# A graph network: contiguous one-hot operands, a root product in pieces, and background work beside six units instead of four

## The diff under test

- The one-hots of `prepare` and of the second graph's columns are laid out with slots or tiles innermost, so that matmul operands are contiguous. The operands that VectorE compares with are spread over short runs (8, 6 or 5 equal numbers) so that its innermost step stays 1. The big iota copies of ScalarE go. `offsets` and `earlier_keys` are turned around as well.
- The nodes' one-hot gets 128 columns in place of 125.
- The bias is two one-pass matmuls (high and low part) in place of one in fp32.
- `root(count)` now issues single steps; 60 steps stand in pieces of 4, 1, 10 and 2, and the rest behind the lists. Stores are by half tile and by 112 and 13 partitions.
- Statistics, scales and transposes come before the slots, the lots' totals before the offsets.
- The first unit's target list is spread by a matmul into `list_now`; the lists are stored in the second stage.
- `LEAD` is 6: `places` is cut into `places`, `tiles_once` and `embeddings`, each beside a unit of its own.

```diff
-        offsets = early[0:EC, types * EC:2 * types * EC].rearrange("p (c k) -> p c k", k=types)
+        offsets = early[0:EC, types * EC:2 * types * EC].rearrange("p (k c) -> p k c", c=EC)
-        is_slot = sb("is_slot", [EP, SLOT, chunk], F16)
+        is_slot = sb("is_slot", [EP, chunk, SLOT], F16)
-        is_node = slot_flat[:, 0:2 * NP * group].rearrange("p (b s t) -> p b s t", b=2, t=group)
+        is_node = slot_flat[:, 0:2 * SLOT * group].rearrange("p (b s t) -> p b s t", b=2, t=group)
...
-                then(v.tensor_tensor(is_slot[:], slot_iota[:], slot_of[:, at].unsqueeze(1).broadcast_to([EP, SLOT, chunk]),
-                                     ALU.is_equal))
+                then(v.tensor_tensor(in_runs(is_slot[:], SLOT_RUN),
+                                     by_runs(iota[0:EP, 0:SLOT], SLOT_RUN).unsqueeze(1).broadcast_to(slot_rows),
+                                     slot_of[:, at].unsqueeze(2).broadcast_to(slot_rows), ALU.is_equal))
...
-                t.matmul(out, ones_f[:, 0:NP], bias_row[:, cols], start=True, stop=False)
-                for f in range(fc):
+            done = [0]
+
+            def root(count):
+
+                for i in range(done[0], done[0] + count):
+                    n, f = i // fc, i % fc
...
+                    if f == 0:
+                        if n >= 2:
+                            pe.wait_ge(o_taken, n - 1)
+                        t.matmul(out, one_row[:, 0:NP], bias_hi[:, cols], start=True, stop=False)
+                        t.matmul(out, one_row[:, 0:NP], bias_lo[:, cols], start=False, stop=False)
...
-                        mm = t.matmul(ps_slot[:, i, 0:tiles], at_slot[:, n % 2, i, :, c], is_tile[:, n % 2, :, c],
+                        mm = t.matmul(ps_slot[:, i, 0:tiles], at_slot[:, n % 2, i, c, :], is_tile[:, n % 2, c, :],
...
+            for n in range(EC // chunk):
+                slots(n)
+                root(4)
+            for n in range(tiles // group):
                 counts(n)
+                root(1)
...
-            root(5)
+            root(10)
...
-                if i == 4:
-                    root(7)
+                root(1 if i < 8 else 0)
...
-            root(8)
-            root(9)
+            pe.wait_ge(first_ready, 1)
+            t.matmul(ps_first, ones[:], first_list[:].rearrange("p t s -> p (t s)"), start=True, stop=True)\
+                .then_inc(first_spread, 1)
+            root(2)
+            root(10 * fc - done[0])
...
-LEAD = 4
+LEAD = 6
...
-            for to, count_to, times in ((slot_iota, SLOT, COLUMNS), (tile_iota, tiles2, COLUMNS), (node_iotas, NP, LOTS)):
+            nc.scalar.copy(node_iotas[:], node_iota[:, 0:NP].unsqueeze(2).broadcast_to([SLOT, NP, LOTS])).then_inc(iotas_ready, 1)
...
-            for n, beside in enumerate((keys_of_edges, running_counts, places_by_key, places)):
+            for n, beside in enumerate((keys_of_edges, running_counts, places_by_key, places, tiles_once, embeddings)):
...
-                    mm = t.matmul(ps_b[:, 0:2 * tiles2], is_slot[:, :, c], is_tile[:, :, :, c],
+                    mm = t.matmul(ps_b[:, 0:2 * tiles2], is_slot[:, c, :], is_tile[:, c, :, :],
```

More of the change, by code:

```diff
@@ L1188, in _ @@
             mm.then_inc(tiles_summed, 1)
+            pe.wait_ge(sums_copied, 1)
+            t.matmul(ps_total, tile_sums[:, :, 0], ones[0:EC, 0:2], start=True, stop=True, skip_group_check=True)\
+                .then_inc(totalled, 1)
             for b in range(rank_banks):
@@ L1202, in _ @@
                 .then_inc(lots_summed, 1)
+            pe.wait_ge(offsets_ready, 1)
+            for b in range(rank_banks):
+                t.matmul(ranks(b), ones[0:EC, 0:EP], offsets[:, keys_of(b), :].rearrange("p k c -> p (k c)"),
+                         start=False, stop=False, skip_group_check=True)
             pe.wait_ge(bases_ready, 1)
@@ L1210, in _ @@
                 .then_inc(types_summed, 1)
-            slots(0)
+            pe.wait_ge(placed, 1)
             for f in range(fc):
                 turn(f)
-            slots(1)
-            root(0)
-            slots(2)
-            root(1)
-            root(2)
-            slots(3)
-            root(3)
-            slots(4)
-            counts(0)
-            counts(1)
-            root(4)
-            for n in range(2, tiles // group):
+            for n in range(EC // chunk):
+                slots(n)
+                root(4)
+            for n in range(tiles // group):
                 counts(n)
+                root(1)
             pe.wait_ge(present_ready, 1)
@@ L1341, in column_rows @@
         def column_rows(slots, tiles):
[L1342 to L1343 removed]
+            return (slots[0:EP, 0:SLOT * COLUMNS].rearrange("p (c s) -> p c s", c=COLUMNS),
+                    tiles[0:EP, 0:2 * tiles2 * COLUMNS].rearrange("p (c a t) -> p c a t", a=2, c=COLUMNS))
         first_rows = cnt_flat[:].bitcast(F16)
```

252 lines of the change are left out of this document (143 added, 109 removed).

## The computation

```python
# layer 0a: 34 relations, a mean over the edges of each kind at each target node
seg = edge_type_34 * n + dst
agg = segment_sum(x[src], seg);  cnt = segment_sum(ones, seg)
h1 = einsum('rni,rio->no', agg / max(cnt, 1), W_rel) + x @ W_root + b_rgcn
# layers 0b, 1a, 1b, 3: normalised sums over all edges
out = segment_sum((h @ W)[src] * dinv[src] * dinv[dst], dst) + b
# layers 2.1 to 2.3: as 0a with the 3 relations of edge_type_3
```

## Where the time went without the edit

| | us |
|---|---|
| median of 3 runs | 1918.2 |
| the runs | 1913.0 to 1918.44 |
| the profiled execution, its own time | 1914.25 |
| its span | 1912.6 |
| TensorE busy / weight loads | 1792.1 (94%) / 1594.5 (83%) |
| VectorE / ScalarE / GpSimd busy | 956.0 / 632.5 / 314.7 |
| mean granted clock, share of 2.4 GHz | 0.928 |
| DMA | 226.5 MB, 118 GB/s |

### One profiled run, no edit

The page is one execution under the profiler, slowest core; times in us unless marked ns, Lnnn a source line. Parts: engine busy times, 40 slices in busy tenths (PEclk is TensorE's granted clock), DMA queues, the critical chain, the costliest instruction groups (busy, mean ns, idle before and its releaser), DMA issues. The chain is left out here.

```text
span 1912.6 us, 28877 instructions
## 1 busy us (share of the span) xinstructions
PE 1792.1 (94%) x10081; PEld 1594.5 (83%) x10082; DVE 956.0 (50%) x1439; ACT 632.5 (33%) x853; POOL 314.7 (16%) x277
## 2 busy tenths in 40 slices
PE   5999969999999999999958897999999999899988
PEld 2458668777899999898848897999988999899988
DVE  6313559756667766765445556223333333433363
ACT  3200045534555555565422223122112222222220
POOL 0000036353334444444220000000000000000000
PEclk9765789999999999999978998999998999999999
DMA  3210058655879878998533121222112222132111
GB/s 119 93 36 0 19 168 227 187 160 162 231 201 266 233 213 238 267 283 248 152 67 107 58 64 45 55 69 84 39 33 75 75 74 63 34 96 59 38 50 48
DMA packets 96001, 226.47 MB, mean 118 GB/s; under 512 B 10274, under 2 KB 36116, under 8 KB 95940
## 3 DMA queue, kind: packets, MB, share of 16 engines
q1 hardware_dynamic: 72951, 153.22, 25.4%
q0 software_dynamic: 19104, 70.00, 15.8%
q10 hardware_dynamic: 3885, 2.41, 0.4%
HBM read 186.23 MB, written 39.36 MB: 118 GB/s over the span
## 5 line engine op out<-in xcount | busy, mean ns | idle before, releaser
L521 PE MATMUL layers_ps_o<-layers_w_hi,layers_g_hi 128*125 128x384 f32 (+1 forms) x1040 | 360.8, 347 | 4.2 <-DVE layers_w_lo L387 4.2
L522 PE MATMUL layers_ps_o<-layers_w_lo,layers_g_hi 128*125 128x384 f32 (+1 forms) x1040 | 360.4, 347 | 0.0
L523 PE MATMUL layers_ps_o<-layers_w_hi,layers_g_lo 128*125 128x384 f32 (+1 forms) x1040 | 359.9, 346 | 0.0
L1955 PE MATMUL l_means_ps<-l_means_w_hi,l_means_g_hi 128*128 128x512 f32 (+1 forms) x912 | 239.6, 344 | 7.1 <-DVE l_means_g_lo L1813 7.1
L1955 PE MATMUL l_means_ps<-l_means_w_hi,l_means_g_lo 128*128 128x512 f32 (+1 forms) x912 | 236.4, 340 | 0.0
L1955 PE MATMUL l_means_ps<-l_means_w_lo,l_means_g_hi 128*128 128x512 f32 (+1 forms) x912 | 235.4, 340 | 0.0
L1602 ACT CAST l_means_w_hi<-w_raw 128x768 fp32r<-128x768 f32 x204 | 170.3, 838 | 196.3 <-PE l_means_ps L1955 184.8
L1802 DVE TENSOR_TENSOR l_means_w_lo<-w_raw,l_means_w_hi 128x768 fp32r<-128x768 f32 x204 | 187.0, 949 | 75.4 <-ACT l_means_w_hi L1602 57.9
L548 PE MATMUL layers_ps_g<-a,h_hi 125*128 125x316 f32 x840 | 197.1, 317 | 28.4 <-DVE h_lo L158 12.2
L521 PEld LDWEIGHTS layers_ps_o<-layers_w_hi,layers_g_hi 128*125 128x125 f32 x1040 | 193.8, 186 | 11.2 <-issue 5.9
L523 PEld LDWEIGHTS layers_ps_o<-layers_w_hi,layers_g_lo 128*125 128x125 f32 x1040 | 193.7, 186 | 5.3
(11 more groups left out here) (305 smaller groups left out, 2234.5 us busy)
## 6 DMA issues: line engine op xcount, KB each, us to landing
w_raw<-in_L_gnn_W_rel SPq DMA_DIRECT2D x204, 384.0 KB, 7.4
layers_w_raw<-in_L_gnn_w_rel SPq DMA_DIRECT2D x39, 384.0 KB, 3.3
layers_w_raw<-in_L_gnn_w_rel SPq DMA_DIRECT2D x21, 448.0 KB, 4.1
layers_a_raw<-adj SPq DMA_DIRECT2D x9, 769.0 KB
layers_w_raw<-in_L_gnn_W SPq DMA_DIRECT2D x18, 384.0 KB, 5.4
l_means_list_now<-targets SPq DMA_DIRECT2D x34, 192.0 KB
layers_w_raw<-in_L_gnn_w_root SPq DMA_DIRECT2D x13, 384.0 KB, 3.9
layers_w_raw<-in_L_gnn_w_root SPq DMA_DIRECT2D x7, 448.0 KB, 6.2
```

Of the source, the lines that this page charges most:

```text
L521: t.matmul(out, g_hi[:, f, rows], w_hi[:, f, cols], start=(f == 0), stop=False)
L522: t.matmul(out, g_hi[:, f, rows], w_lo[:, f, cols], start=False, stop=False)
L523: mm = t.matmul(out, g_lo[:, f, rows], w_hi[:, f, cols], start=False, stop=(f == fc - 1))
L1955: mm = t.matmul(ps_y[j][:, o0:o1], g[:, f, at], w[:, f, o0:o1], start=(f == 0 and opens and g is g_hi and w is w_hi), stop=(f == fc - 1 an ...
```

## A guess before measuring

TensorE's own order of work was taken to bound the kernel nearly throughout. First stage 74 us plus means stage 42 made 116 off 1914.25, 1798, plus half the median's 4 us excess: 1800 us; own range 1776 to 1820, 8 in 10 1774 to 1838.

## On the chip

Change in run time: -7.0%.

The changed kernel takes 1781.8 us (median of 4 runs, 1780.5 to 1782.7), the kernel before 1915.6 in the same runs: ratio 0.9302, 95% interval 0.9281 to 0.9323. The forecast was 1800 us. Its mechanism held, and the gain is a seventh larger than the sum said: the two profiled spans differ by 132.5 us, where 116 were forecast.

What follows compares the result with a forecast made beforehand.

Steps and rivals of the forecast that it cites:

- Slots: First stage, 170 slot matmuls: contiguous operands take them from 58.3 us to 20, gain 38 (30 to 43).
- rival 3: Slot and column matmuls: the stride isn't the price, so they stay as they are; 1875 us, chance 7%.
- Counts: First stage, 186 count matmuls: 128 weight columns take them from 40.4 us to 12, gain 28 (0 if padding does nothing).
- Root: First stage, the same 60 root steps: high clock among dense chunks and low clock for single steps nearly cancel; 3 us charged.
- Gaps: First stage: a root piece covers the 4.6 us wait before the counts, but none stands before the inversion; net 0.
- First unit: Means stage start: the target list is already in place, so TensorE starts about 3.2 us earlier (2 to 3.8).
- Column groups: Means stage: 85 column matmuls save 28 us and the matmuls after each group 4; 30 of 32 taken (22 to 34).
- Lead units: Means stage: fewer iota copies and three separate pieces remove TensorE's 2.88 us wait at 350.35; 4.5 us, at least 2.9.
- Second pass: Second pass: matmuls fall from 7.6 us to 2.0, VectorE's chain gets 1.2 us longer; gain 4.4 (3 to 5.6).
- the low clock: First stage: the clock stays low, roots 16 us more, slots 6, bias 1.4; 1824 us, chance 14%.
- rivals 2 and 4: For 2, see rival 2; 4: VectorE pays per run in the three chunk operations, kernel slower than before, chance 3%.
- rival 2: Runs of 8 cost VectorE its packed rate: five chunks 20 us more, second pass 5 more; 1825 us, chance 8%.

Runs made afterwards that it cites:

- stride_scan: Changed kernel with the second graph's 17 column matmuls reading the same one-hots at moving steps 2, 4, 8, 17 and stationary step 17; 1796.2 us in its only run.
- pad_only: Kernel before the change with one edit, the nodes' one-hot of the count matmuls at 128 columns in place of 125; 1887.7 us, ratio 0.9849.
- dense_roots: Changed kernel without the single root steps beside the counts (6) and the inversion (8), which stand behind the lists instead; 1775.8 us, ratio 0.9262.
- store_whole: Changed kernel with each half tile of the root product stored in one transfer of 125 partitions, not 112 and 13; 1785.6 us in two runs.
- runs1: Changed kernel with SLOT_RUN = 1 and TILE_RUN = 1 in place of 8 and 6, in both graphs; 1822.2 us in its one run.

## Review

### Why the prediction was right, and where its sizes were off

- **Slots**: term 38, measured 58.2 - 17.1 = 41.1 (busy time). The 17 us worked out from the earlier trace rows was right; the 3 us added for exposed weight loads was not needed. `stride_scan` confirms the moving step as the price, which rival 3 denied.
- **Counts**: term 28, measured 40.4 - 12.1 = 28.3, confirmed alone by `pad_only`. That is the fast weight load of the Trainium skill (TensorE: Matmul & The Clock Gate, Weight-path perf modes), on with 128 weight columns that aren't fp32: the trace agrees, 12.0 us for 186 matmuls in place of 40.4.
- **Bias**: term 9, measured 7.2 from start to start. Two of the ten pairs, one in the counts and one in the inversion, run low, 0.93 us in place of 0.54.
- **Transposes**: 5.3, all gained.
- **Root**: charged 3, and it gained 2.7 (its steps, each up to the start or the wait behind it, sum to 56.5 before, 53.8 after). Mis-sized, with the wrong sign: the roots beside strided chunks had begun low (6.3 to 6.9 us), and in the dense chunks they run high. Of the 14 single steps beside the counts and the inversion 11 run low as foreseen, 1.42 us each; the first beside the counts and the first two in the inversion take 0.75 to 0.88. `dense_roots` shows that the 14 cost about 6 us where they stand.
- **Later start**: charged 4, measured 2.6.
- **Gaps**: this is the step that failed, "Net 0". TensorE's waits between the first chunk and the last root fell from 8.4 to 3.1 us: the one before the counts from 4.63 to 1.33, the one at L1230 (0.57) and the five in the inversion (1.5) to nothing. I had set the cover by root pieces against a new wait behind the whole sums, where no root seemed to stand any more. That was misread: the line `root(6)` there meant the seventh half before and means six steps now, so the wait did not come. A slip beside it: a contiguous chunk is 34 x 0.087 = 3.0 us by the prediction's own price, not 3.2 (2.8 measured); it changes no term.
- **End**: term 1, measured 3.3. `store_whole` gives the split 1.1 of it.
- The eight terms above sum to 90.6 us in place of 74, and the first three lines of the table, up to the store's 3.3 us, give 92.7; the last 2 us are edges between groups. No single cause makes the surplus: roots 5.7, gaps 5.3, slots 3, end 2.
- **First unit**: term 3.2, measured 2.9 (255.66 - 247.74 = 7.9 us from the stage's first instruction before, 159.99 - 155.01 = 5.0 now).
- **Column groups**: term 30, 34 measured: five units lie 44.2 us over plain ones before and 10.2 after, waits aside. Matmuls slowed behind a group are nearly gone with the slow group.
- **Lead units**: term 4.5. The 2.9 us wait, which stands in TensorE's unit 4, went, and unit 3 lost another 1.8 us. Its wait beside `places_by_key`, one unit and not two ahead of the other, fell from 4.0 to 3.5. Then the sum lacked the wait for code, 4.8 us, and two short waits without a releaser grew by 1.2. Units 0 to 32 thus gave 32.8 in place of 34.5.
- **Second pass**: term 4.4, measured 3.1. Its 17 column matmuls take 3.2 us, not the 2.0 taken for them: they follow a wait of 5.1 us and run at a granted clock of 0.56. This wait, for VectorE's chain, was 3.6 us before.
- **Rivals**: the low clock came in the counts and the inversion, in the first chunk and in the steps behind short matmuls, not in the dense chunks behind it. The runs keep VectorE's rate (1.27 us, before 1.36), which rules out rivals 2 and 4; `runs1` shows what rival 2 would have cost, 21 us in the first stage. On the 4-byte rule (the Trainium skill, VectorE: DVE Perf Modes, Mode 2x_1P), the runs of 5 stand in this row:

```profile
10.83 1.96 DVE L986 TENSOR_TENSOR prep_early<-prep_early,prep_tile_sums 85x2890 f16<-85x2890 f16 x1
```

  The runs of 8 work at 2176 / 1.27 = 1.71 numbers per ns, by which 2890 take 1.69 us; runs of 5 cost 0.3 us over that, not the 1.7 at most that the prediction had worked out from the rule.

The time is in the forecast's own range, 1776 to 1820. The causes of the three large terms, slots, counts and column groups, are shown by runs of their own. In the total, errors of both signs met: 16.6 us too little in the first stage, and against it 4.8 us of a wait that the sum lacked.

### What to carry to other kernels

Divide a matmul group's busy time by its moving columns before looking at anything else: a price per column that is the same at both clocks is the operand's layout, and of a matmul's two operands it is the moving one that has to be contiguous. Pad fp16 weights to 128 columns when many short matmuls use them. Keep long matmuls together and away from thin ones: each block behind thin matmuls pays once for the low clock, so a few large blocks are better than many steps, unless they cover a wait. When a slow group becomes quick, ask what it hid, loads of code included.

### What had not been expected of the hardware

- The moving operand's price over its step: 0.11, 0.21, 0.42, 0.43 us for 240 fp16 columns at steps 2, 4, 8, 17 at the high clock, against 0.10 contiguous; 0.19, 0.21 and 0.42 at steps 2, 4 and 8 at the low one. A stationary operand with step 17 costs nothing in either stage.
- A wait of 3.9 to 5.7 us in ten traces, bound to where the code lies, when TensorE leaves a loop, which 128 instructions ahead of it moved to the end of another loop.
- Comparisons in runs of 8 are no slower than with all operands spread in full, 1.27 against 1.36 us for 2176 numbers.
